# Two pieces of TensorE work placed earlier in each step of a merged first-layer pipeline

### What is the reference?

```
h = tok(x)                                          # embeddings, layer norm
h = h + attn0(layernorm(h))                         # one head over 256 columns
# ffn0(layernorm(h)):
a = rmsnorm(x) ; q = a@Wq+bq ; k,v = split((a@Wdown+bdown)@Wup+bup)   # 16 heads of 16
x = x + softmax(q k^T / 4) v @ Wo + bo              # attention across tokens
a = rmsnorm(x) ; gate = softmax(a@Wg+bg)
out = x + einsum('btd,edf,bte->btf', a, We, gate)   # 8 dense experts, 256x256 each
```

### What was edited?

In each step TensorE issues the q-k-v projection of t ahead of the second scores of u, instead of after them. It issues the first expert pair of w right after the gate's logits, ahead of the one-head scores and transposes, instead of after them. Nothing is added or removed, and no other engine's list changes.

```diff
@@ in step_ab of TensorE
-            if u is not None:
-                pe.wait_ge(s["b_aug"], 64 * (u + 1))
-                pe.wait_ge(s["b_V"], u + 1)
-                for g in range(4):
-                    for j in range(4):
-                        ins = pe.matmul(PS[:, j, g * P:(g + 1) * P], block_of(1, u % 2, j, g, 25),
-                                        block_of(0, u % 2, j, g, 25), start=True, stop=True)
-                ins.then_inc(s["b_S2"], 1)
             if t is not None:
...
                 product(b4, kt(xT[t % 2]), kt(w_qkv, 0, 2 * D), None)
                 product(b5[:, 0:D], kt(xT[t % 2]), kt(w_qkv, 2 * D, 3 * D), "b_qkv")
+            if u is not None:
+                pe.wait_ge(s["b_aug"], 64 * (u + 1))
+                pe.wait_ge(s["b_V"], u + 1)
+                for g in range(4):
+                    for j in range(4):
+                        ins = pe.matmul(PS[:, j, g * P:(g + 1) * P], block_of(1, u % 2, j, g, 25),
+                                        block_of(0, u % 2, j, g, 25), start=True, stop=True)
+                ins.then_inc(s["b_S2"], 1)
             if w is not None:
...
                 product(b7[:, D:D + E], kt(eT[w % 2]), kt(w_g), "c_lg")
+            if w is not None:
+                experts(0)
             if (q is not None or z is not None) and due(2 * i):
                 pe.wait_ge(s["b_exp"], 2 * i)
             if q is not None:
...
                 product(b0[:, 0:P], kt(xTA[q % 2]), kt(uT[q % 2]), "a_S")
...
                 transpose(b2, xn[z % 2], KD, "a_T")
-            if w is not None:
-                experts(0)
```

### What did one profiled run look like?

How to read it: one execution, slowest core, us unless ns; L and a number is a source line. 1 busy time by engine, 2 the same in 40 slices (tenths; PEclk the granted TensorE clock), 3 DMA queues, 4 the chain that set the end, 5 groups by cost and what they waited for, 6 DMA issues and landing times.

```text
span 853.0 us, 16451 instructions
## 1 busy us (share of the span) xinstructions
PE 735.5 (86%) x5914; PEld 482.3 (57%) x5915; DVE 423.2 (50%) x933; ACT 239.1 (28%) x527; POOL 315.3 (37%) x563
## 2 busy tenths in 40 slices
PE   1856899998999999986899999998529999999993
PEld 1544565555655655543576667665416666666662
DVE  3755577667776565523566575655342222222221
ACT  1223434433344433331233333333201111111110
POOL 4863455555554332324222222120022343434331
PEclk9987899999999999998999999999659999999997
DMA  7400000000000000005900000000280111111110
GB/s 216 125 14 7 8 7 8 9 1 2 2 3 2 1 2 2 1 2 201 308 27 14 27 26 26 15 26 26 77 271 26 39 44 43 41 45 45 39 33 12
DMA packets 27507, 38.87 MB, mean 46 GB/s; under 512 B 5101, under 2 KB 20654, under 8 KB 27440
## 3 DMA queue, kind: packets, MB, share of 16 engines
q1 hardware_dynamic: 23360, 27.73, 10.0%
q0 software_dynamic: 4080, 10.23, 4.2%
HBM read 31.52 MB, written 7.21 MB: 45 GB/s over the span
## 4 chain that ended last, share of the span: by engine, by line
PE 73%; DVE 7%; DMA 5%; SPq 4%; issue 4%; ACT 3%; POOL 2%; DVEq 0%; POOLq 0%; ACTq 0%
PE PS L591 28%; PE PS L876 14%; PE PS L891 8%; PE PS L763 4%; PE PS L604 4%; PE PS L585 3%; DMA W<-W 3%; SPq L373 3%; PE PS L769 2%; PE PS L630 2%; PE PS L710 2%; PE PS L779 2%; PE PS L909 2%; SPq L325 2%; ACT W L930 2%
## 5 line engine op out<-in xcount | busy, mean ns | idle before, releaser
L591 PE MATMUL PS<-W 128*128 128x256 f32 (+3 forms) x968 | 309.2, 461 | 20.0 <-ACT W L930 7.5
L591 PEld LDWEIGHTS PS<-W 128*128 128x128 f32 x968 | 162.3, 198 | 108.9 <-issue 74.3
L930 ACT ACTIVATE W<-PS 128x256 f32<-128x256 f32 (+2 forms) x210 | 82.3, 408 | 241.2 <-PE PS L585 120.3
L876 PE MATMUL PS<-W,late 128*128 x368 | 121.7, 475 | 1.8 <-DVE late L1482 1.8
L876 PEld LDWEIGHTS PS<-W,late 128*128 128x128 f32 x368 | 67.9, 194 | 40.2 <-issue 11.9
L585 PE MATMUL PS<-ident,W 128*128 128x128 f32 x288 | 50.0, 288 | 22.1 <-DVE W L1144 19.3
L415 POOL TENSOR_SCALAR rs<-mv 128x1 f32<-128x1 f32 x80 | 19.7, 246 | 120.0 <-DVE mv L1136 119.2
L430 POOL TENSOR_TENSOR rs<-rs,neghalf 128x1 f32<-128x1 f32 x96 | 57.0, 594 | 8.0
L585 PEld LDWEIGHTS PS<-ident,W 128*128 128x128 f32 x288 | 33.9, 143 | 43.0 <-issue 27.6
L544 POOL DMA_INDIRECT out<-v_all,si x23 | 23.2, 1009 | 90.0 <-DVE v_all L1458 86.1
L520 POOL TENSOR_TENSOR pad<-W 128x256 f32<-128x256 f32 x32 | 22.5, 725 | 81.2 <-DVE W L1369 81.2
(11 more groups left out here) (168 smaller groups left out, 1044.4 us busy)
## 6 DMA issues: line engine op xcount, KB each, us to landing
W<-in_gateT SPq DMA_DIRECT2D x8, 704.0 KB, 9.7
W<-in_upT SPq DMA_DIRECT2D x8, 704.0 KB, 11.0
W<-in_downT SPq DMA_DIRECT2D x8, 640.0 KB, 10.4
W<-in_L_ffn_We SPq DMA_DIRECT2D x8, 256.0 KB, 6.3
xn_rows<-W SPq DMA_DIRECT2D x16, 128.0 KB, 1.7
h_rows<-h SPq DMA_DIRECT2D x16, 128.0 KB, 1.8
W<-W SPq DMA_DIRECT2D x64, 2.0 KB
W<-in_downT SPq DMA_DIRECT2D x8, 64.0 KB, 11.0
```

What stands on the lines that cost most here:

```text
L591: ins = pe.matmul(dst, a, b, start=n == 0, stop=n == len(lhsT) - 1)
L876: ins = pe.matmul(PS[:, 1 + 2 * half + n, 0:IH], xsT[u][:, k, :], w, start=k == 0, stop=k == KD - 1)
L930: act.activation(dst, src, ACT.Copy, **k).then_inc(s[sem], 1)
```

### What were the times without the change?

| what | value |
|---|---|
| median of three runs | 855.71 us |
| profiled execution, its own time | 854.76 us |
| span of the profiled execution | 853.0 us |
| PE busy | 735.5 us (86%) |
| VectorE (DVE) busy | 423.2 us (50%) |
| ScalarE (ACT) busy | 239.1 us (28%) |
| GpSimd (POOL) busy | 315.3 us (37%) |
| exponentials of the 16-head attention, L950 | x32, mean 1021 ns |
| second scores, L630, all steps | busy 20.6 us, idle before them 18.7 us, released by a DMA |
| granted TensorE clock, mean | 0.949 |

### What was expected?

TensorE was taken to set the pace where the change acts, with two short waits per steady step. The terms summed as 855.7 + 1 - 3.1 - 0.8, about 852.8 us, range 848.5 to 856.3.

### What happened to the run time?

The kernel now needs 1.6% less time.

| what | before | after |
|---|---|---|
| median | 856.15 us (4 runs) | 841.36 us (839.26 to 844.32, 4 runs) |
| ratio to before | | 0.9835, 95% interval 0.9813 to 0.9858 |
| span of the profiled execution | 853.0 us | 839.7 us |
| VectorE busy | 423.2 us | 419.9 us |
| mean granted clock | 0.949 | 0.947 |

The kernel became faster by 14.8 us; 852.8 us had been forecast, with 848.5 as the lower end.

A forecast was written before the change was run, and what follows sets the result against it.

The forecast's parts named there:

- the freed time comes back as a wait for VectorE: Steady steps: the 0.90 us DMA wait isn't saved but reappears as a longer VectorE wait ahead of the first scores.
- its whole list behind it as well: Steady steps: VectorE's one-head maximum slips 0.4 to 0.5 us, its list too; the one-head addition comes about 0.1 us later.
- Steady steps give nothing: 11 x +0.1: Some eleven steady steps: each first scores about 0.1 us later, about +1 us in all.
- The first steps: Steps 1 and 2: second scores waited 3.14 and 2.34 us; 1.3 and 1.8 us taken back, 3 us together.
- The last steps: Last steps, without one-head work: DMA wait goes, part returns ahead of the second expert pair; some 0.8 us gained.
- The rival named for the other side: Eleven steps: VectorE's list also waits for ScalarE's gate exponential, 0.3 us more each; 856 us or more; slower given 0.15.

### Why was the prediction wrong?

The prediction was 852.8 us with 848.5 to 856.3 us; the kernel took 841.36 us against 856.15. The direction was right; three terms of the sum were mis-sized, and the largest of them had the wrong sign.

**The main cause of the measured outcome** has two parts. First, TensorE's waits for the four small DMAs are filled with the projection: 3.14 and 2.34 us in steps 1 and 2, 0.90 us in each later one up to step 15. In the steady steps this needs the second move as well, since TensorE would otherwise wait 1.52 us for the exponentials; the expert pair fills that place. With only the projection moved the kernel took 858.49 us and with only the expert pair moved 866.05 us, both against 854.57 us, and with both 841.36 against 856.15 us. The projection alone loses only in the steady steps: in steps 1 and 2 it keeps 4.5 us of the 5.7 us that both moves gain, in the last three the whole 2.3 us, and in steps 3 to 11 it loses 10.8 us. Second, in steps 3 to 9 the new order ended a collision between VectorE and GpSimd. The change was not aimed at it and the forecast didn't know of it, so that part is luck; it is most of what those steps gained: 0.37 of 0.52 us a step.

**That the freed time comes back as a wait for VectorE** was right in kind. VectorE takes the maximum of the one-head scores, with which its list starts, 0.36 us later after TensorE comes free (0.4 to 0.5 us had been forecast), and the wait ahead of the first scores grew from 0.38 to 0.84 us.

**The step that failed** is "its whole list behind it as well" slips, with a list of fixed length, and from it "Steady steps give nothing: 11 x +0.1". The list, from that maximum to the addition of the one-head output, got shorter, from 6.30 to 5.79 us. Its scaling of the gates, an instruction of 8 columns, took 735 ns in the median before and 291 ns after. Before, it met one of GpSimd's additions of 256 columns. Counted from the first scores, the change moved the bias that starts those additions, and the additions with it, 1.59 us ahead and the scaling 0.37 us back, and the two no longer meet. With GpSimd's additions pushed 0.5 us later, so that they meet again, the scaling took 0.66 us and a step 20.16 instead of 19.79 us. Slip, slack and shorter list together give 0.36 - 0.37 - 0.51 = -0.52 us for the addition, where +0.1 was forecast; a step measured 19.79 instead of 20.31 us. The Trainium skill, "GPSIMD Engine Reference", section "Key points", says that GpSimd shares its SBUF interfaces with VectorE and contends with VectorE instructions in a two-port mode or with two SBUF inputs. The traces agree as to the contention: 0.73 or 0.66 us where the two start together, 0.29 us where they don't. In which mode this instruction runs, no run here shows.

**Not all steps were alike.** In steps 10 and 11 no new sequence enters the pipeline, so VectorE's list lacks the update and statistics of one; there the list is not the later one, the first scores wait 0.38 us as before, and the whole DMA wait is saved: 19.33 instead of 20.31 us. The forecast of about +1 us for the steady steps stands against -5.7 us measured in steps 3 to 12.

**The first steps** were sized at 3.1 us (1.3 and 1.8 us) and gave 5.7 us. Step 1 gave 1.5 us, close to its term: of the 3.14 us, 2.06 us came back as a wait for the exponentials, as the pipeline has no expert pair there yet. Step 2 gave 4.15 us. Its term counted the DMA wait and not the clock. Before, TensorE waited 1.95 us ahead of the first scores of step 1, then 0.60 us, then 2.34 us ahead of the second scores, and the granted clock was 0.54 from 83.00 to 85.00 us, 0.50 from there to 91.50 us and 1.00 again from 94.00 us: partly at 1.2 GHz. After, with waits of 1.32 and 1.35 us and none ahead of the second scores, it was 1.00 throughout, 2.4 GHz. TensorE's matmuls in step 2 were busy for 18.80 us before and 15.62 us after. The second scores took 2.09 and 1.17 us, the bundle of four products behind the first scores 1.87 and 1.13 us. The Trainium skill, "TensorE: Matmul & The Clock Gate", section "What's actually happening", says that the array's clock is halved after idleness and released by activity; the trace agrees, with 0.50 behind these waits and 1.00 behind the busy stretch after them. With the new order in steps up to 2 alone the kernel took 848.76 us, 5.8 us less than before, and step 2 took 17.98 us instead of 22.13. No run changes the clock alone. But in all four traces with the projection ahead of the second scores in step 2 its granted clock is 1.00, and in both with the DMA wait still there it is 0.77 or 0.78.

**The last steps** were sized at 0.8 us and gave 2.3 us: the wait of 0.90 us went in each of three steps and only 0.2 us came back ahead of the second expert pair.

**The rival named for the other side**, that VectorE would wait for ScalarE's gate exponential and cost 0.3 us a step, didn't come about: VectorE runs from the one-head maximum to the addition without such a wait in the steady steps.

The traces show 1.0 us given back behind the pipeline. A stretch in the attention of layer 1 had a granted clock of 0.87 after (546 to 586 us) and 0.96 before (560 to 600 us), but no run isolates it, so it stays open.

### What carries over to other kernels?

When work is moved ahead of a wait, look at once for the wait that the delayed instruction starts: here one had to be filled with the projection and the next with the expert pair, and each move alone made the kernel slower. When a forecast says that a chain on another engine will slip, don't carry its length over unchanged: look in it for instructions far longer than their size (735 ns for 8 columns) or of two durations in one trace (289 and 735). Here they marked a collision that a change of timing ended; in another kernel it could as well begin one. And cost idle time at the ends of a pipeline at the clock that follows it, and steps without the full set of stages by themselves.

### What did the runs show of the hardware?

A VectorE TENSOR_SCALAR of 128x8 took 0.29 us alone and 0.64 to 0.77 us when a GpSimd TENSOR_TENSOR of 128x256 (0.73 us) began within 0.1 us of its start; it ended within 0.1 us of that one's end. A GpSimd addition that had begun 0.5 or 0.6 us before it left it at 0.29 us, though the two still overlapped by 0.1 to 0.2 us. In step 2 of three traces it took 0.49 to 0.52 us, where an indirect gather of GpSimd (1.08 us) had begun 0.53 to 0.56 us before it; no run isolates that one.

The granted clock fell in a busy stage with short, repeated waits. With only the projection moved, TensorE waited 1.52 us in each step, and every third step took 22.66 instead of 21.02 us. In such a step, stretches with the same columns as in the section on the result:

```profile
196.00:199.20 3.20, 3.18 (x10) 1.64 (x10) 2.36 (x8) 1.01 (x5) 2.12 (x4) 0.68 0.00 0
199.20:200.60 1.40, 1.40 (x16) 0.60 (x18) 0.35 (x1) 0.46 (x2) 0.00 (x0) 0.51 0.00 0
200.60:206.00 5.40, 5.25 (x48) 3.65 (x38) 3.32 (x9) 2.52 (x8) 1.70 (x5) 1.00 0.00 2
```

Behind the 1.52 us wait the granted clock was 0.68 and then 0.51, and the expert pair took 3.24 us instead of 1.88. In the step behind it, with the same wait of 1.52 us, they took 1.88 us. The full change, whose waits ahead of the first scores are about 0.84 us, shows 1.00 over 100 to 300 us. With GpSimd's additions pushed later those waits were 1.21 to 1.55 us, and the clock stayed at 1.00 too. So no run here shows what makes the clock fall in one step and not in the next.
